# Softmax denominators by transfers instead of matmuls, four banks for the maxima, values projected early

## The diff under test

The denominators no longer go through TensorE. A DMA gathers the four denominator rows of `outs` (4 x 512) onto 128 partitions x 16, VectorE inverts them, a DMA stores them in DRAM, and a third reads them back, each row broadcast to 32 partitions. `misc_ps` is gone; its bank is the fourth bank of the maxima, and the "turn" takes one slot in their rotation. ScalarE, no longer VectorE, copies the turned maxima. The values are projected between the second and the third projection, into banks of the scores. Rows are placed two tiles at a time after every fourth maximum tile, in another order. LEAD is 48 and not 44, and the heads and the order of score and maximum tiles alternate between the two halves of the rows at every matmul.

```diff
-    BANKS = 3
-    LEAD = STEPS + 12
+    BANKS, MAX_BANKS = 3, 4
+    LEAD = STEPS + 16
...
-    SIDES = ((KEY, 0), (KEY, 1), (QUERY, 1), (QUERY, 0))
+    COPY_AT = (TURN_AT - LEAD) % STEPS
+    INVERT_AT = STEPS - 8
+    SIDES = ((KEY, 0), (QUERY, 1), (KEY, 1), (QUERY, 0))
+    PLACED = [(0, 0), (1, 0), (0, 1), (1, 1), (0, 2), (1, 2), (2, 0), (2, 1), (2, 2), (0, 3), (1, 3), (2, 3)]
+    PLACED += [(3, j) for j in range(GROUPS)]
+    FIRST, BATCH_OF = 3, 2
...
-    SCORE_HEADS, MAX_HEADS = (0, 2, 1, 3), (2, 0, 3, 1)
+    SCORE_HEADS, MAX_HEADS = (2, 0, 3, 1), (0, 2, 1, 3)
...
# SyncE
+            def gather_sums(u):
+                sp.wait_ge(out_read, u + 1)
+                if u >= 2:
+                    sp.wait_ge(inverted_ready, u - 1)
+                sp.dma_start(by_token[:, u % 2], outs[HD::P // GH, u % 2]).then_inc(gathered[u % 2], 16)
+            def spread_inverses(u):
+                sp.wait_ge(inverted_ready, u + 1)
+                if u >= 2:
+                    sp.wait_ge(attended_ready, u - 1)
+                sp.dma_start(inverse_rows[u % 2].rearrange("(p c) -> p c", p=P), inverted[:, u % 2]).then_inc(stored[u % 2], 16)
+                sp.wait_ge(stored[u % 2], (u // 2 + 1) * 16)
+                by_head = inverse_rows[u % 2].rearrange("(h o t) -> h o t", h=GH, o=1)
+                sp.dma_start(inverses[:, u % 2], by_head.broadcast_to([GH, P // GH, N])).then_inc(inverses_loaded[u % 2], 16)
+            move_shift(1)
             for u in range(1, UNITS):
-                move_shift(u)
+                gather_sums(u - 1)
+                spread_inverses(u - 1)
+                if u + 1 < UNITS:
+                    move_shift(u + 1)
+            gather_sums(UNITS - 1)
+            spread_inverses(UNITS - 1)
...
# ScalarE
-            def keep_inverses(u):
-                act.wait_ge(misc_done, nth("spread", u))
...
+            def copy_shift(u):
+                act.wait_ge(turn_done, u + 1)
...
-                        if u > 0 and (kb, h) == (OUT_AT, 1):
+                        if u > 0 and (kb, h) == (0, GH - 1):
                             read_out(u - 1)
-                        if u > 0 and (kb, h) == (SPREAD_AT + 1, 1):
-                            keep_inverses(u - 1)
+                        if u + 1 < UNITS and kb * GH + h == COPY_AT:
+                            copy_shift(u + 1)
...
# VectorE
+            def invert(u):
+                dve.wait_ge(gathered[u % 2], (u // 2 + 1) * 16)
...
+                nc.vector.reciprocal(inverted[:, u % 2], by_token[:, u % 2]).then_inc(inverted_ready, 1)
...
+                if m % STEPS == INVERT_AT and u >= 2:
+                    invert(u - 2)
...
# TensorE
-            for i in range(len(SIDES)):
-                project(i)
+            project(0)
+            project(1)
+            project_values(0)
+            project_values(1)
+            project(2)
+            project(3)
...
-                if m % 2 and m // 2 < len(BETWEEN):
-                    what, n = BETWEEN[m // 2]
-                    (place_rows if what == "place" else project_values)(n)
+                if m % 4 == 3:
+                    for t in range(more, min(more + BATCH_OF, len(PLACED))):
+                        place_rows(t)
+                    more += BATCH_OF
...
+                        if at % 2:
+                            beside(n + LEAD)
...
-                        beside(n + LEAD)
+                        if at % 2 == 0:
+                            beside(n + LEAD)
...
-                    if kb == FLIP_AT and u > 0:
-                        flip_sums(u - 1)
-                    if kb == SPREAD_AT and u > 0:
-                        spread_inverses(u - 1)
             apply(UNITS - 1, CPB - 1)
-            flip_sums(UNITS - 1)
-            spread_inverses(UNITS - 1)
```

More of the change, by code:

```diff
@@ L65, in wait_apart, with attend @@
     engine.sem_inc(passed, 1)
-def attend(nc, io, held):
+def attend(nc, io, inverse_rows, held):
     UQ = N // P
@@ L77, in attend @@
     SCORES = UNITS * STEPS
-    BANKS = 3
-    LEAD = STEPS + 12
+    BANKS, MAX_BANKS = 3, 4
+    LEAD = STEPS + 16
     TURN_AT = 6
     PROBS = 12
-    OUT_AT, FLIP_AT, SPREAD_AT = 1, 2, 4
     QUERY, KEY = 0, 1
-    SIDES = ((KEY, 0), (KEY, 1), (QUERY, 1), (QUERY, 0))
[L86 to L93, removed]
-    SCORE_HEADS, MAX_HEADS = (0, 2, 1, 3), (2, 0, 3, 1)
+    COPY_AT = (TURN_AT - LEAD) % STEPS
[4 more added lines that the diff above has]
+    FIRST, BATCH_OF = 3, 2
+    MOVES = [(0, 0), (1, 0), (0, 1), (1, 1)] + [(t, side) for t in range(2, len(PLACED)) for side in range(2)]
+    SCORE_HEADS, MAX_HEADS = (2, 0, 3, 1), (0, 2, 1, 3)
     with ExitStack() as ctx:
@@ L126, in attend @@
         bv = shift_t[0:1, 1]
-        by_token = sb("b_by_token", [P, 2, UQ, GH])
+        by_token = sb("b_by_token", [P, 2, N * GH // P])
+        inverted = sb("b_inverted", [P, 2, N * GH // P])
         outs, inverses = sb("b_outs", [P, 2, N]), xt
@@ L146, in attend @@
         chain, shift_ready, shift_copied = sem("b_chain"), sem("b_shift_ready"), sem("b_shift_copied")
-        misc_done, by_token_ready = sem("b_misc_done"), sem("b_by_token_ready")
+        turn_done, inverted_ready = sem("b_turn_done"), sem("b_inverted_ready")
+        gathered, stored = [sem(f"b_gathered{k}") for k in range(2)], [sem(f"b_stored{k}") for k in range(2)]
+        inverses_loaded = [sem(f"b_inverses_loaded{k}") for k in range(2)]
         scored, probs_ready, probs_used = sem("b_scored"), sem("b_probs_ready"), sem("b_probs_used")
         out_cleared, out_read = sem("b_out_cleared"), sem("b_out_read")
-        attended_ready, inverses_ready = sem("b_attended_ready"), sem("b_inverses_ready")
+        attended_ready = sem("b_attended_ready")
         block = ctx.enter_context(nc.Block())
@@ L160, in tile_at @@
             if u == 0:
-                half, i = divmod(i, STEPS // 2)
-                return u, MAX_HEADS[2 * half + i % 2], i // 4, i // 2 % 2
-            return u, MAX_HEADS[i % GH], i // GH // 2, i // GH % 2
+                return u, i // 2 % UQ, i // 16, i // 8 % 2 * 2 + i % 2
+            return u, i // GH // 2, i // GH % 2, i % GH
         def rows_of(h):
@@ L172, in moved, with ready_for, place_bank, bank_of @@
             return 1 + max(at for at, move in enumerate(MOVES) if move[0] == t)
[L175 to L180, removed]
+        def ready_for(u):
+            return max(moved(t) for t, (i, j) in enumerate(PLACED) if i < 3 and j == u)
+        def place_bank(t):
+            return (t + 2) % BANKS
+        ring = []
+        for m in range(max(SCORES, (UNITS + 1) * STEPS)):
+            if m % STEPS == TURN_AT and m >= STEPS:
+                ring.append(("turn", m // STEPS - 1))
+            if m < SCORES:
+                ring.append(("max", m))
+        def bank_of(what, n):
+            return ring.index((what, n)) % MAX_BANKS
         @block.sync
@@ L198, in move_shift @@
                         sp.dma_start(q[(1 - h) * ROWS // 2 + s::ROWS, pair_of(j, h), half * N:(half + 1) * N].bitcast(F32),
-                                     shift_t[s * GH + h:(s + 1) * GH:2, u % 2]).then_inc(shift_loaded[u % 2], 16)
+                                     shift_t[s * GH + 2 * h:s * GH + 2 * h + 2, u % 2]).then_inc(shift_loaded[u % 2], 16)
+            def gather_sums(u):
[11 more added lines that the diff above has]
+                sp.dma_start(inverses[:, u % 2], by_head.broadcast_to([GH, P // GH, N])).then_inc(inverses_loaded[u % 2], 16)
             move_shift(0)
             sp.dma_start(wqkv[:], io["wqkv"]).then_inc(w_loaded, 16)
-            later = [name for name in held if name in io and name not in ("ident", "of_sum")]
+            later = [name for name in held if name in io and name != "ident"]
             for name in later:
@@ L282, in read_out @@
                 nc.scalar.activation(outs[:, u % 2], out_ps[:], ACT.Copy).then_inc(out_read, 1)
[L284 to L285 removed]
+            def copy_shift(u):
+                act.wait_ge(turn_done, u + 1)
                 if u >= 2:
[L287 to L288 removed]
+                    act.wait_ge(shift_loaded[u % 2], u // 2 * SHIFTS * 2 * 16)
+                nc.scalar.activation(shift_t[:, u % 2], max_ps[0:SHIFTS * GH, bank_of("turn", u)], ACT.Copy).then_inc(shift_copied, 1)
             take_high(0)
+            read_value(0)
             take_high(1)
+            read_value(1)
             act.wait_ge(rows_ready, 2)
@@ L295, in _ @@
             read_placed(*MOVES[1])
+            read_placed(*MOVES[2])
             take_high(3)
-            for t, side in MOVES[2:2 * FIRST]:
+            for t, side in MOVES[3:]:
                 read_placed(t, side)
[L299 to L304, removed]
+            copy_shift(0)
             for u in range(UNITS):
@@ L342, in split @@
             def split(u):
-                part = [shift[:, u % 2, :, s].rearrange("p q h -> p h q") for s in range(SHIFTS)]
+                part = [shift[:, u % 2, :, s] for s in range(SHIFTS)]
```

(84 more changed lines are left out.)

23 lines of the change are left out of this document (10 added, 13 removed).

## The computation

```python
q, k, v = x @ wq.T + bq, x @ wk.T + bk, x @ wv.T + bv      # 16 heads of 8
q, k = q * cos + rotate_half(q) * sin, k * cos + rotate_half(k) * sin
attn = softmax(q @ k.T / sqrt(8), axis=-1)                  # 1024 x 1024 for each head
x = layernorm(x + (attn @ v) @ wo.T + bo)
```

## The kernel as it stood

| | before |
|---|---|
| median of three runs | 470.09 us |
| the profiled execution's own time | 468.85 us |
| its span, slowest core (all: 457.7 to 467.1) | 467.1 us |
| TensorE matmul busy | 398.5 us (85%) |
| VectorE busy | 274.2 us (59%) |
| ScalarE busy | 247.9 us (53%) |
| GpSimd busy | 75.7 us (16%) |

### One profiled run, no edit

One profiled execution on the slowest core, in us unless ns is written; L12 is line 12 of the kernel. 1 busy time (PEld: TensorE's weight loads), 2 busy tenths in 40 slices (PEclk: granted clock), 3 DMA queues, 4 the chain that ended last, 5 costly groups with the idle time before them and its releaser, 6 DMA issues. The chain is left out here.

```text
span 467.1 us, 6664 instructions; the slowest of 8 cores (457.7 to 467.1 us)
## 1 busy us (share of the span) xinstructions
PE 398.5 (85%) x2458; PEld 237.0 (51%) x2458; DVE 274.2 (59%) x594; ACT 247.9 (53%) x477; POOL 75.7 (16%) x96
## 2 busy tenths in 40 slices
PE   3699999898998989898988878867999999994772
PEld 1244453333333434343332346555999999993531
DVE  0855688888888788888820004344544455686335
ACT  1455617666667666667676622415545534652332
POOL 3600000001010110601010131223333324222000
PEclk9955558999999999999999879979999999995755
DMA  6000027100000000000000000000000000000000
GB/s 169 0 0 0 1 87 245 48 0 3 2 1 2 1 2 1 1 1 4 1 4 0 1 2 0 0 2 0 1 1 1 1 2 0 1 1 1 0 0 22
DMA packets 7298, 7.16 MB, mean 15 GB/s; under 512 B 2689, under 2 KB 5409, under 8 KB 7138
## 3 DMA queue, kind: packets, MB, share of 16 engines
q1 hardware_dynamic: 6402, 5.62, 4.0%
q10 hardware_dynamic: 864, 1.12, 0.8%
HBM read 6.34 MB, written 0.26 MB: 14 GB/s over the span
## 5 line engine op out<-in xcount | busy, mean ns | idle before, releaser
L369 DVE TENSOR_REDUCE b_half_max<-b_max_ps 128x1 f32<-128x512 f32 x256 | 159.3, 682 | 31.3 <-PE b_max_ps L432 31.3
L312 ACT ACTIVATE b_early<-b_score_ps 128x512 f32<-128x512 f32 x256 | 135.3, 603 | 71.4 <-PE b_score_ps L509 70.8
L432 PE MATMUL b_max_ps<-b_k,b_q 64*128 64x512 f32 x256 | 101.3, 516 | 6.8 <-DVE b_half_max L369 5.7
L509 PE MATMUL b_score_ps<-b_q,b_k 64*128 64x512 f32 x256 | 93.4, 457 | 13.7 <-ACT b_early L312 13.6
L509 PEld LDWEIGHTS b_score_ps<-b_q,b_k 64*128 64x128 f32 x256 | 42.4, 190 | 84.5 <-ACT b_early L312 66.5
L485 PE MATMUL b_out_ps<-b_early,b_v 128*9 128x512 f32 x512 | 69.4, 615 | 2.6 <-ACT b_outs L282 2.6
L432 PEld LDWEIGHTS b_max_ps<-b_k,b_q 64*128 64x128 f32 x256 | 43.8, 204 | 25.3 <-DVE b_half_max L369 20.2
L222 POOL TENSOR_TENSOR held_attended<-b_outs,a_xt 128x512 f32<-128x512 f32 x8 | 10.2, 1281 | 233.1 <-ACT a_xt L288 233.1
L1050 DVE SCALAR_TENSOR_TENSOR d_state<-d_state,held_keep,d_ps 128x512 f32<-128x512 f32 x14 | 10.5, 748 | 30.6 <-PE d_ps L1127 29.6
L889 ACT ACTIVATE d_qkv<-d_ps 128x256 f32<-128x256 f32 x32 | 11.9, 382 | 29.7 <-DVE d_by_sin L962 29.7
L363 DVE RECIPROCAL b_by_token<-b_misc_ps 128x16 f32<-128x16 f32 x8 | 2.1, 258 | 36.4 <-PE b_misc_ps L456 36.4
(11 more groups left out here) (175 smaller groups left out, 557.9 us busy)
## 6 DMA issues: line engine op xcount, KB each, us to landing
b_wqkv<-in_wqkv SPq DMA_DIRECT2D x1, 1536.0 KB, 6.6
b_early<-in_cos ACTq DMA_DIRECT2D x2, 256.0 KB, 7.1
a_xt<-in_xT SPq DMA_DIRECT2D x2, 256.0 KB, 6.9
b_early<-in_sin ACTq DMA_DIRECT2D x2, 256.0 KB, 8.4
b_q<-b_shift_t SPq DMA_DIRECT2D x32, 4.0 KB
held_w<-in_w SPq DMA_DIRECT2D x2, 256.0 KB, 6.7
held_residual<-in_x SPq DMA_DIRECT2D x1, 512.0 KB, 3.9
a_w<-in_w SPq DMA_DIRECT2D x2, 128.0 KB, 5.3
```

Of the source, the lines that this page charges most:

```text
L312: nc.scalar.activation(probs[:, n % PROBS], score_ps[:, n % BANKS], ACT.Exp, scale=float(1.0 / np.sqrt(np.float32(HD)))).then_inc(probs_re ...
L369: nc.vector.tensor_reduce(half_max[:, u % 2, hh, qb, keys:keys + 1], max_ps[:, m % BANKS], AX.X, ALU.max).then_inc(max_read, 1)
L432: nc.tensor.matmul(max_ps[:, m % BANKS], q[rows_of(hh), pair_of(j, hh), first:first + P], k_[rows_of(hh), pair_of(j, hh), keys * N:(keys + ...
L509: nc.tensor.matmul(score_ps[:, n % BANKS], k_[rows_of(h), pair_of(j, h), kb * P:(kb + 1) * P], q[rows_of(h), pair_of(j, h), half * N:(half ...
```

## On the chip

The kernel now needs 7.9% less time.

The changed kernel is faster: the ratio of its time to that of the kernel before is 0.9208, 95% interval 0.9156 to 0.9259, which makes 432.4 us out of 469.62. (The plain median of its runs, 444.72 us, includes runs in which cores of one die were granted a lower clock; the ratio leaves those out.) The forecast was 455 us, between 446 and 466. The direction was right, but the forecast gain of 15 us is less than half of the measured 37.

A forecast was written before the change was run, and what follows sets the result against it. The prediction took TensorE to bound the attention, at half clock in the opening. Its terms summed as 470 - 15 - 2 - 5 + 2 + 5 = 455 us, 8 times in 10 between 446 and 466.

The forecast's parts named there:

- TensorE bounds the stage, and VectorE has room: Attention, steady 30 us: TensorE busy 26.90, VectorE 24.80; VectorE loses its copy and lets a unit shrink by over 2.2 us.
- Fifteen microseconds for the flips and spreads, taken off TensorE: Units: removing flips and spreads saves about 2.2 us in each of eight, seven in the steady stretch, some 15 us.
- The fourth bank should win perhaps 2 us more of TensorE's waits for maxima.: Attention: a fourth bank for the maxima shortens TensorE's waits for them, perhaps 2 us gained.
- Five microseconds for the early values: Opening: values costing 4.2 + 4.1 us move into the first 20 us, where TensorE is busy for only 10.96; 5 us gained.
- Two microseconds lost to four more maximum tiles ahead: Opening at half clock: four more maximum tiles run there, about 2 us lost.
- Five microseconds for the end, where nothing hides the transfers: End of last unit: three exposed transfers, 6 to 9 us together, replace some 3 us of work; 5 us lost.
- The feared stall of VectorE for each gather: Units: VectorE waits 2 to 3 us per gather amid its maxima, eating the 15 us; about 473 us; slower had chance 0.11.

## Looking back

### Why the prediction was right in direction and far too small

The largest part of the measured gain of 37 us is that of the fourth PSUM bank for the maxima. With everything else of the change and only three banks in their rotation, the kernel took 449.9 us; with four, 432.4. That is 17.5 us, half of it in the units (a unit is 32 score tiles, eight blocks of four) and half in the opening, the stretch up to the first score. What the bank would bring by itself in the kernel before was not tried. Moving the denominators by transfers, put alone into the kernel before, brought 8.9 us (469.0 to 460.2). The other 10.3 us lie between 460.2 and 449.9 us: the rest of the change without the bank. By the lengths of the blocks this is mostly the turn, in which the maxima are transposed (its block and the one ahead of it took 7.30 us and then 6.33), and the earlier reading of the output (a block of 3.14 us and then 2.75). The prediction had no term for these 10 us.

- **TensorE bounds the stage, and VectorE has room.** Half right. TensorE is the busiest engine before and after, and VectorE had the room: TensorE went from 26.90 to 29.68 us busy of 30, VectorE from 24.80 to 28.68. But the sum counted little more than removed matmuls, while TensorE's 3.1 us of idle in 30 were waits that the change ends too. Of the 4.2 us that a unit lost, only 1.85 stood in the blocks of the flips and spreads.
- **Fifteen microseconds for the flips and spreads, taken off TensorE.** Right in mechanism and nearly in size. With the transfers alone the stretch from first to last score went from 201.0 to 186.8 us. The size is partly luck: a unit lost 1.53 us and not the 2.2 taken from the busy time (with the idle counted in, the rows make 2.3), since a stall next to the removed matmuls came to light (a block of 2.72 us became 3.04), and some 3 us came from a clock fall that moved out of the stretch.
- **"The fourth bank should win perhaps 2 us more of TensorE's waits for maxima."** This is the step that failed; it measured 17.5 us. I sized it by the idle that the profile of before puts down to VectorE's reductions, 5.7 us:

```profile
L432 PE MATMUL b_max_ps<-b_k,b_q 64*128 64x512 f32 x256 | 101.3, 516 | 6.8 <-DVE b_half_max L369 5.7 <-issue 1.1
```

But in every plain block of four steps the fourth maximum tile started 0.13 us later than the score tile beside it, whose wait carried ScalarE's name. Until that tile's bank was free, the output matmuls behind it could not start either. With three banks given back to the changed kernel, a unit rose from 21.32 to 22.70 us: five plain blocks went from 2.59 to 2.72 us, which makes 0.7 together, and the turn's block and the one ahead of it, where the turn takes its slot among the maxima, lost another 0.7. The other half I did not look for at all: with three banks, seven of eight cores had the clock at 1.2 GHz from about 26 to 74 us and the first score at 65 to 68 us; with four, half of the cores kept 2.4 GHz up to 43 us and the others got it back by 31 us, and the first score came at 52 to 58. That the bank does this is shown by giving it back alone; how it acts on the clock stays open.
- **Five microseconds for the early values (the projection of v, moved into the first 20 us).** Wrong in the time. With the values put back among the placings of q and k the changed kernel took 432.7 us, the same; the median core's first score came 1.9 us later, the slowest core's did not. The opening was shortened, by 9.6 us, but by the clock. The sum took the half clock of the opening as given and shifted work within it. Yet in the kernel before itself, two of eight cores had the clock back at 34 us and their first score at 57.4 and 57.8 us, while the slowest had it at 67.2. These are windows of the kernel before, first of one of the two (core 3), then of the slowest core (us; busy us of TensorE, weight loads, VectorE, ScalarE, GpSimd; clock; DMA share; GB/s):

```profile
35.00:40.00 5.00, 5.00 (x22) 2.66 (x21) 3.64 (x7) 3.36 (x7) 0.00 (x0) 1.00 0.00 0
```

```profile
35.00:40.00 5.00, 5.00 (x12) 2.30 (x12) 3.25 (x6) 4.09 (x6) 0.00 (x0) 0.50 0.00 0
```

The spans and clocks of all eight cores would have shown that some 9 us hung on the clock there.

- **Two microseconds lost to four more maximum tiles ahead.** Not tried by itself. All that the change does to the opening, without the fourth bank, left the slowest core's first score at 66.3 us, where it was 67.2.
- **Five microseconds for the end, where nothing hides the transfers.** Right: the step from the last score to the output projection went from 8.1 to 13.4 us, with a chain of 1.84 us for the gather, 1.43 us for the store and 4.91 us for the broadcast load. The load alone was longer than the 2 to 3 us that I had allowed it.
- **The feared stall of VectorE for each gather, which would have ended at 473 us.** It did not come: the block in which the inversion stands takes 2.59 us, as long as any plain one.

The Trainium skill (TensorE: Matmul & The Clock Gate, "A second HAM failure mode: psum-queue depth-cycling") tells of a kernel whose clock went back and forth between its two levels because of short idles between groups of matmuls, as it cycled through PSUM banks. The runs agree in part: with three banks, the groups of the opening had an idle of 0.36 us each on the cores at 1.2 GHz, and over four runs of eight cores the mean clock stayed under 0.9 in 30 of 32. But one core with such idles, of 0.54 to 0.56 us, kept 2.4 GHz up to 43.5 us. And with the idles filled by extra matmuls, half the cores still had the low mean clock, and one of them stayed at 1.2 GHz at 5.00 us busy of 5.00.

### What to carry to other kernels

When tiles rotate through banks and an in-order engine feeds two consumers, look for the tile that is issued last in each round: here the profile named the wait that came first, while the bank that was freed a tenth of a microsecond later set the pace. Price one more bank by that delay in every round, and by what the rounds lose in which something else takes a bank, not by the idle in its name. Where the cores of one program differ in span and clock, find the stretch in which they part before taking its clock as given, because a change there can bring the slowest core to the state that others already had.

### What the runs showed of the hardware that was not expected

- TensorE can stay at 1.2 GHz for a long time under work that the profile shows as unbroken. With three banks and filled idles, core 7 had 5.00 us busy of 5.00 in each 5 us from 25 to 55 us and was at 1.2 GHz throughout, while core 1 of the same run, with 4.76 of 5.00 in each 5 us from 25 to 40 us, was at 2.4 GHz there. The durations agree with the recorded clock: a placing matmul (`a_low`) took 0.63 us on core 7 and 0.40 on core 1. The first score came at 66.1 us on the one and at 54.0 on the other.
- The broadcast load of 256 KB took 4.91 us up to the instruction that it releases, longer than a plain load of 512 KB (4.1 us up to its landing). In the window from 235 to 240 us it kept the 16 DMA engines busy for a share of 0.15, which is 2.4 engines, and where it was busiest for 0.26, which is 4.2:

```profile
235.00:240.00 5.00, 0.00 (x0) 0.00 (x0) 0.00 (x0) 0.00 (x0) 0.95 (x1) 0.50 0.15 52
...
236.00:237.00 1.00, 0.00 (x0) 0.00 (x0) 0.00 (x0) 0.00 (x0) 0.00 (x0) 0.50 0.26 102
```

The Trainium skill (DMA: Bandwidth & Descriptors, "Rules for kernel authors") says that an outermost dimension of fewer than 16 entries confines a transfer to at most as many engines; this load's outermost dimension is the four heads. Both shares are in keeping with that, but no run here changed the order of its dimensions.
